# Sparse attention: value product 128 columns wide, head weights as products of their own, probability transposes split around the last projections

**Trace summary.** How to read it: one execution, slowest core, us unless ns; L and a number is a source line. 1 busy time by engine, 2 the same in 40 slices (tenths; PEclk the granted TensorE clock), 3 DMA queues, 4 the chain that set the end, 5 groups by cost and what they waited for, 6 DMA issues and landing times. The chain is left out here.

```text
span 569.6 us, 12885 instructions
## 1 busy us (share of the span) xinstructions
PE 460.7 (81%) x3030; PEld 379.2 (67%) x3030; DVE 416.6 (73%) x1641; ACT 356.8 (63%) x1088; POOL 302.0 (53%) x332
## 2 busy tenths in 40 slices
PE   2899985389999968889988999999773498888881
PEld 1788974389999855556665666666552387777771
DVE  4788874958888813988888888888875866766761
ACT  2567751267778717888888878888731266666550
POOL 4454340264444155767667667665500267777772
PEclk9989995599999989999999999999955599999997
DMA  9912232033333310011111111110010032222220
GB/s 278 329 40 78 57 78 57 1 90 100 96 99 95 71 33 10 9 29 31 28 30 34 33 29 46 28 28 21 19 39 20 1 87 71 82 69 75 72 63 4
DMA packets 46083, 35.08 MB, mean 62 GB/s; under 512 B 14341, under 2 KB 41096, under 8 KB 46040
## 3 DMA queue, kind: packets, MB, share of 16 engines
q1 hardware_dynamic: 40024, 19.85, 12.1%
q0 software_dynamic: 6016, 14.75, 10.0%
HBM read 21.27 MB, written 13.76 MB: 62 GB/s over the span
## 5 line engine op out<-in xcount | busy, mean ns | idle before, releaser
L394 POOL DMA_INDIRECT xg<-rows,gidx x78 | 76.3, 978 | 63.9 <-DVE yo L1104 39.2
L588 PE MATMUL ps<-xgT,w 128*128 128x128 f32 x624 | 85.5, 280 | 3.4 <-ACT xgT L777 3.0
L599 PE MATMUL ps<-w,hT 128*128 128x128 f32 x624 | 82.6, 275 | 0.1
L588 PEld LDWEIGHTS ps<-xgT,w 128*128 128x128 f32 x624 | 75.6, 191 | 8.6 <-ACT xgT L777 4.9
L599 PEld LDWEIGHTS ps<-w,hT 128*128 128x128 f32 x624 | 75.9, 192 | 0.5 <-ACT hT L783 0.5
L1083 DVE TENSOR_SCALAR hT<-ps,w 128x128 f32<-128x128 f32 x156 | 47.4, 345 | 27.2 <-PE ps L588 21.8
L619 PE MATMUL ps<-xbT,WB 128*128 128x256 f32 x224 | 60.5, 401 | 7.8 <-ACT iq L828 3.9
L774 ACT ACTIVATE w<-WE 128x512 f32 x78 | 48.2, 618 | 22.1 <-issue 9.0
L619 PEld LDWEIGHTS ps<-xbT,WB 128*128 128x128 f32 x224 | 39.5, 193 | 20.3 <-ACT iq L828 10.1
L1225 DVE MATCH_REPLACE8 wk<-m,wk 128x256 f32<-128x256 f32 x128 | 51.4, 408 | 0.1
L783 ACT ACTIVATE hT<-ps,w 128x128 f32<-128x128 f32 x156 | 48.1, 362 | 1.3 <-PE ps L588 0.8
(11 more groups left out here) (160 smaller groups left out, 1082.5 us busy)
## 6 DMA issues: line engine op xcount, KB each, us to landing
WE<-w_experts SPq DMA_DIRECT2D x1, 4096.0 KB, 14.7
rows<-xf SPq DMA_DIRECT2D x32, 128.0 KB, 1.9
rows<-X SPq DMA_DIRECT2D x32, 128.0 KB, 1.9
x<-yo SPq DMA_DIRECT2D x39, 64.0 KB, 1.6
X<-x SPq DMA_DIRECT2D x4, 512.0 KB, 6.1
xg<-rows,gidx POOLq DMA_INDIRECT x78, 2.9
WB<-w_idx SPq DMA_DIRECT2D x1, 640.0 KB
out<-yo,sidx POOLq DMA_INDIRECT x39, 2.3
```

Source lines behind the costliest of these rows:

```text
L394: pool.indirect_dma_start(xg[j % G_RING][:, :], None, rows_dram[n], bass.IndirectOffsetOnAxis(ap=gidx[:, j:j + 1], axis=0)).then_inc(f["g" ...
L588: mm = pe.matmul(bank[r + 2 * (k // 2)][:, k % 2 * P:(k % 2 + 1) * P], w1[r][:, k * P:(k + 1) * P], xgT[r][:, :], start=True, stop=True)
L599: mm = pe.matmul(bank[4 + r][:, 0:D], hT[r][:, k, :], w2[r][:, k * D:(k + 1) * D], start=(k == 0), stop=(k == FC - 1))
```

**Old kernel.**

| | before |
|---|---|
| time, median of 3 | 573.24 us (571.2 to 573.89) |
| profiled execution | 571.41 us |
| its span in the profile | 569.6 us |
| TensorE busy | 460.7 us (81%) |
| VectorE busy | 416.6 us (73%) |
| ScalarE busy | 356.8 us (63%) |
| GpSimd busy | 302.0 us (53%) |
| mean granted TensorE clock | 0.921 |

**Computes.**

```python
# L0_attn_b_ref: B, S, D = 16, 256, 128; 4 index heads of 64; TOP_K 32
qkv = x @ w_qkv.T + b_qkv
Q, K, V = jnp.split(qkv, 3, axis=-1)
Q, K = (_rope(Q), _rope(K))
iq = (x @ w_iq.T + b_iq).reshape(B, S, IDX_HEADS, IDX_DIM)
ik = x @ w_ik.T + b_ik
iw = x @ w_iw.T + b_iw                                  # 4 head weights per token
head_scores = jax.nn.relu(jnp.einsum('bqhd,bkd->bhqk', iq, ik))
index_scores = jnp.einsum('bhqk,bqh->bqk', head_scores, iw)
_, top_idx = jax.lax.top_k(index_scores, k)
...
logits = jnp.einsum('bqd,bkd->bqk', Q, K) * scale + attn_bias
attn = jax.nn.softmax(logits, axis=-1)
attn_out = jnp.einsum('bqk,bkd->bqd', attn, V)
return attn_out @ w_o.T + b_o
```

**Modification.** The head weights leave the value product: they become a product of their own (one bias row of 8 columns, and 4 columns for each chunk), after the second half of the transposes, into a free part of bank 5, with a tile `iw`, a copy by ScalarE and a semaphore `iwe` of their own. The value product is 128 wide and both chunks go to bank 3. The transposes of the probabilities of chunk 0 stay ahead of the last projections, those of chunk 1 move behind them. GpSimd computes the inverse deviations ahead of the gather of a step instead of behind it. PSUM is declared as eight tensors instead of one.

```diff
-        ps = ctx.enter_context(nc.psum_tensor("ps", [P, 8, 512], F32))
-        bank = [ps[:, i, :] for i in range(8)]
+        bank = [ctx.enter_context(nc.psum_tensor(f"bank{i}", [P, 512], F32)) for i in range(8)]
...
-        vb = [sb(f"vb{i}", [P, C, VW]) for i in range(2)]
+        vb = [sb(f"vb{i}", [P, C, D]) for i in range(2)]
+        iw = [sb(f"iw{i}", [P, C, IDX_HEADS]) for i in range(2)]
...
@@ GpSimd
+            inverse_std(-1)
             for s in range(B + 2):
                 b, r = s, s % 2
-                inverse_std(s - 1)
                 if b < B:
...
                     add_heads(b, r, 1)
+                inverse_std(s)
                 if b + 3 < B:
                     gather_x(b + 3)
-            inverse_std(B + 1)
...
@@ TensorE
                             for c in range(C):
-                                to = bank[3 + 2 * c][:, S:S + VW]
-                                pe.matmul(to, ones[0:1, :], vo_row[:, :], start=True, stop=False)
-                                mm = pe.matmul(to, xbT[r][:, c * P:(c + 1) * P], WVO[:, :], start=False, stop=True)
+                                pe.matmul(to[:, c * D:(c + 1) * D], ones[0:1, :], vo_row[:, :], start=True, stop=False)
+                                mm = pe.matmul(to[:, c * D:(c + 1) * D], xbT[r][:, c * P:(c + 1) * P], WVO[:, :],
+                                               start=False, stop=True)
...
+                def turn_probabilities(b, r, c):
+                    pe.wait_ge(b_["exp"], C * b + c + 1)
+                    for k in range(C):
+                        mm = pe.transpose(bank[4][:, c * S + k * P:c * S + (k + 1) * P], pr[r][:, c, k * P:(k + 1) * P], ident)
+                    return mm
...
                     after(pe, b_["prT"], b)
-                    for c in range(C):
-                        pe.wait_ge(b_["exp"], C * b + c + 1)
-                        for k in range(C):
-                            mm = pe.transpose(bank[4][:, c * S + k * P:c * S + (k + 1) * P], pr[r][:, c, k * P:(k + 1) * P], ident)
-                    mm.then_inc(b_["PT"], 1)
+                    turn_probabilities(b, r, 0)
                 if st.on(0, B):
                     project(3)
+                if st.on(2, B):
+                    turn_probabilities(b, r, 1).then_inc(b_["PT"], 1)
+                if st.on(0, B):
+                    b, r = st.item(0), st.slot(0, 2)
+                    pe.matmul(bank[5][:, S:S + C * IDX_HEADS], ones[0:1, :], rowc[:, 0:C * IDX_HEADS], start=True, stop=False)
+                    for c in range(C):
+                        mm = pe.matmul(bank[5][:, S + c * IDX_HEADS:S + (c + 1) * IDX_HEADS], xbT[r][:, c * P:(c + 1) * P],
+                                       WB[:, 9 * D:9 * D + IDX_HEADS], start=False, stop=(c == C - 1))
+                    mm.then_inc(b_["pj"], 1)
...
@@ ScalarE
                         else:
                             after(act, b_["PV"], C * (b - 1))
-                            after(act, b_["wk"], C * (b - 1))
-                            act.activation(vb[r][:, :, :], ps[:, 3:6:2, S:S + VW], ACT.Copy).then_inc(b_["pje"], 1)
+                            act.activation(vb[r][:, :, :], src.rearrange("p (c d) -> p c d", c=C), ACT.Copy).then_inc(b_["pje"], 1)
...
                     projected(3)
+                    act.wait_ge(b_["pj"], 5 * (b + 1))
+                    after(act, b_["wk"], C * (b - 1))
+                    act.activation(iw[r][:, :, :],
+                                   bank[5][:, S:S + C * IDX_HEADS].rearrange("p (c h) -> p c h", c=C),
+                                   ACT.Copy).then_inc(b_["iwe"], 1)
...
                         if c == 0:
                             after(act, b_["hs"], C * (b - 1))
-                            act.wait_ge(b_["pje"], 8 * (b + 1))
+                            act.wait_ge(b_["iwe"], b + 1)
```

More of the change, by code:

```diff
@@ L31 @@
 KEEP_ROUTE, KEEP_GATHER = 32, 60
-VW = D + IDX_HEADS
 MAGIC = 1.5 * 2.0**23
@@ L145, in build @@
         WB = sb("WB", [P, 10 * D])
-        WVO = sb("WVO", [P, VW])
+        WVO = sb("WVO", [P, D])
         bout_bc = sb("bout_bc", [P, D])
         bo_row = sb("bo_row", [1, D])
-        vo_row = sb("vo_row", [1, VW])
-        rowc = sb("rowc", [1, C * E])
+        vo_row = sb("vo_row", [1, D])
+        rowc = sb("rowc", [1, C * (IDX_HEADS + E)])
         far = sb("far", [P, 1])
@@ L271, in build @@
         b_ = {k: sem(f"b_{k}") for k in
-              ("wvo", "row", "vo", "st", "mv", "ve", "rs", "nb", "xb", "T", "xbT", "pj", "pje", "rp", "qr",
+              ("wvo", "row", "vo", "iwe", "st", "mv", "ve", "rs", "nb", "xb", "T", "xbT", "pj", "pje", "rp", "qr",
                "idx", "rel", "prt", "hs", "s1", "wk", "v", "pen", "S", "ttr", "exp", "PT", "prT", "PV",
@@ L306, in _ @@
             sp.dma_start(WR[:, :], w_router).then_inc(ld_w, 16)
-            sp.dma_start(vo_row[:, D:VW], b_iw).then_inc(ld_w, 16)
             for c in range(C):
-                sp.dma_start(rowc[:, c * E:(c + 1) * E], b_r).then_inc(ld_w, 16)
+                sp.dma_start(rowc[:, c * IDX_HEADS:(c + 1) * IDX_HEADS], b_iw).then_inc(ld_w, 16)
+                sp.dma_start(rowc[:, C * IDX_HEADS + c * E:C * IDX_HEADS + (c + 1) * E], b_r).then_inc(ld_w, 16)
             sp.dma_start(WB[:, :], w_idx).then_inc(ld_wb, 16)
@@ L370, in _ @@
                     b, r = st.item(1), st.slot(1, 2)
-                    pool.wait_ge(ld_w, 80)
+                    pool.wait_ge(ld_w, 96)
                     pool.wait_ge(a_pt, b + 1)
@@ L404, in _ @@
             pool.wait_ge(b_["row"], 1)
-            pool.tensor_tensor(vo_row[:, 0:D], vo_row[:, 0:D], bo_row[:, :], ALU.add).then_inc(b_["vo"], 1)
+            pool.tensor_tensor(vo_row[:, :], vo_row[:, :], bo_row[:, :], ALU.add).then_inc(b_["vo"], 1)
             route_pool(0)
@@ L472, in router @@
                 after(pe, t["lg"], b)
-                pe.matmul(where, ones[0:1, :], rowc[:, :], start=True, stop=False)
+                pe.matmul(where, ones[0:1, :], rowc[:, C * IDX_HEADS:], start=True, stop=False)
                 for c in range(C):
@@ L515, in _ @@
                 if st.base == 6:
-                    pe.wait_ge(ld_w, 80)
+                    pe.wait_ge(ld_w, 96)
                 if st.on(6, B):
@@ L641, in _ @@
                     pe.wait_ge(b_["xb"], b + 1)
-                    after(pe, b_["pje"], 8 * b)
+                    after(pe, b_["iwe"], b)
                     after(pe, tails[1]["xfT"], b - 3)
@@ L672, in _ @@
                         for k in range(C):
-                            mm = pe.matmul(bank[7][:, c * D:(c + 1) * D], prT[r][:, c, k * P:(k + 1) * P], vb[r][:, k, 0:D],
+                            mm = pe.matmul(bank[7][:, c * D:(c + 1) * D], prT[r][:, c, k * P:(k + 1) * P], vb[r][:, k, :],
                                            start=(k == 0), stop=(k == C - 1))
@@ L685, in _ @@
                 if st.on(3, B):
-                    pe.wait_ge(b_["pje"], 8 * (st.item(0) + 1) if st.on(0, B) else 8 * B)
+                    pe.wait_ge(b_["iwe"], st.item(0) + 1 if st.on(0, B) else B)
                     turn_xf(1, st.item(3), st.slot(3, 2), bank[5][:, 0:S])
@@ L755, in route_scalar @@
                     act.wait_ge(b_["wvo"], 1)
-                    act.activation(vo_row[:, 0:D], bank[3][0:1, 0:D], ACT.Copy).then_inc(b_["row"], 1)
-                    act.activation(WVO[:, 0:D], bank[4][:, 0:D], ACT.Copy)
-                    act.activation(WVO[:, D:VW], WB[:, 9 * D:9 * D + IDX_HEADS], ACT.Copy).then_inc(b_["vo"], 1)
+                    act.activation(vo_row[:, :], bank[3][0:1, 0:D], ACT.Copy).then_inc(b_["row"], 1)
+                    act.activation(WVO[:, :], bank[4][:, 0:D], ACT.Copy).then_inc(b_["vo"], 1)
                 act.wait_ge(rt["slots"], 5 * n + 1)
@@ L819, in projected @@
                 def projected(pair):
-                    act.wait_ge(b_["pj"], 4 * b + pair + 1)
+                    act.wait_ge(b_["pj"], 5 * b + pair + 1)
                     for i in (2 * pair, 2 * pair + 1):
@@ L870, in _ @@
                             ins = act.activation(part[r][:, c, h, :], rel[r][:, c, h, :], ACT.Copy,
-                                                 scale=vb[r][:, c, D + h:D + h + 1])
+                                                 scale=iw[r][:, c, h:h + 1])
                         ins.then_inc(b_["prt"], 1)
@@ L1183, in _ @@
                         dve.wait_ge(b_["hs"], C * b + c + 1)
-                        dve.scalar_tensor_tensor(wk[r][:, c, :], rel[r][:, c, 2, :], vb[r][:, c, D + 2:D + 3], head_sum[r][:, c, :],
+                        dve.scalar_tensor_tensor(wk[r][:, c, :], rel[r][:, c, 2, :], iw[r][:, c, 2:3], head_sum[r][:, c, :],
                                                  ALU.mult, ALU.add).then_inc(b_["s1"], 1)
@@ L1187, in _ @@
                         dve.wait_ge(b_["s1"], C * b + c + 1)
-                        dve.scalar_tensor_tensor(wk[r][:, c, :], rel[r][:, c, 3, :], vb[r][:, c, D + 3:D + 4], wk[r][:, c, :],
```

(1 more changed line is left out.)

**Forecast.** The prediction took ScalarE, waiting on TensorE's stretch before the value copy, to bound sparse attention. About 0.35 us plus 0.16 to 0.2 us made 0.5 us a step, 7 us over 14 steps: 579 us, 80% between 572.5 and 584.5.

**After the run.** Change in run time: +2.5%.

| | before | after |
|---|---|---|
| time, median of 10 | 572.19 us (570.79 to 574.58) | 586.15 us (583.01 to 589.84) |
| profiled execution, and its span | 571.41 us, 569.6 us | 589.08 us, 587.3 us |
| TensorE busy | 460.7 us | 480.1 us |
| VectorE busy | 416.6 us | 426.2 us |
| ScalarE busy | 356.8 us | 358.3 us |

The kernel before was timed again beside the changed one, so its median is of more runs here. The kernel became slower: ratio 1.0247, 95% interval 1.0216 to 1.0277, or 14.0 us. The profiled execution of after is one of its slower ones, 2.9 us above the median; its last 3 us should not be explained as if every run had them.

The account below looks back on a forecast made before the run.

Parts of the forecast that it names:

- 0.93 + 0.1 - 0.4 - 0.3: TensorE ahead of ScalarE's value copy in sparse attention: added and saved times, together reaching that copy about 0.35 us later.
- this stretch is where the step is set: Sparse attention: TensorE's transposes, last projections and product with the values hold up ScalarE's value copy; ScalarE idles 16.3 us behind them.
- the narrower value products would save 0.4 us: TensorE's four value products: 128 instead of 132 columns, at 0.29 us each instead of 0.40, save 0.4 us.
- the split saves about 0.3 us: TensorE's transposes of the probabilities: projecting while the second exponential runs saves about 0.3 us a step.
- the copy of the probabilities can hide the narrow products: After the second transposes: head-weight products can run behind the copy of the turned probabilities, 0.60 us and hand-overs.
- 0.1 us for the exposed part: The copy of the turned probabilities, formerly hidden behind the value products: 0.1 us added to TensorE's way to the value copy.
- the narrow products cost 0.93 us: TensorE's one-row product and two narrow ones for the head weights: 0.93 us, read from the router's same trio.
- the head weights' copy on ScalarE adds 0.16 to 0.2 us: ScalarE in each sparse attention step: one more small copy, 0.16 to 0.2 us, lying in the cycle.
- the forecast of 0.5 us a step: Sparse attention cycle: TensorE's delay and ScalarE's extra copy together add 0.5 us a step, 7 us over 14 full steps.
- GpSimd's new order counts for nothing: Inverse deviations ahead of the gather: VectorE's wait shrinks, but ScalarE doesn't wait for its item, so nothing is counted.

Follow-up runs that it names:

- the first four experiments: Transposes split, narrow products without that split, GpSimd's order, each alone, and bias products side by side; timed with the kernel before at 573.78 us: 581.77, 589.02, 573.09, 565.85 us.

**Why the prediction was right and wrong.**

**The side was right, the size too small.** Forecast were 579 us, 572.5 to 584.5; measured were 586.15 us against 572.19 us before. The main cause of the loss is the stretch of TensorE's work from the first transposes of the probabilities to the product with the values. ScalarE's value copy waits for that product, and from the value copy to the next first transposes both kernels take the same 8.7 us. The stretch, up to the value copy, grew from 3.97 to 4.64 us, and a step from 12.68 to 13.34 us at full clock: 9.4 of the 14.0 us over 14 full steps. Two branches fill it: the three narrow products for the head weights (0.78 us), and the copy of the turned probabilities (0.60 us), which starts only after the second transposes. With the split alone the kernel took 581.8 us, with the narrow products alone 589.0 us, with both 586.15 us. With the narrow products moved into TensorE's wait for the exponentials, and no split, it took 574.85 us. In the forecast the stretch grew by 0.33 us (0.93 + 0.1 - 0.4 - 0.3); measured were 0.67 us (0.78 + 0.09 - 0.02 - 0.18, in the same order: the narrow products, what is exposed of the copy, the value products, the split with the second transposes taken back in).

**That this stretch is where the step is set: right.** The growth of a step is found in it to the hundredth: the stretch grew by 0.67 us, the step by 0.66 us.

**That the narrower value products would save 0.4 us: wrong, and this is the step that failed.** The prediction took 0.26 us for a 128-column product from four that follow one another with 128-row weights (up to the modelled end of the last; from start to start it is 0.98 us, 0.25 each), and allowed 0.29 us. The value products alternate with one-row bias products, and took 0.41 us each after the change, 0.42 us before it. The four together saved 0.02 us, 5.3 us less over 14 steps than the forecast had. With the two bias products put side by side, at the old width, the four fell from 1.59 to 1.20 us and the kernel from 573.8 to 565.9 us. The neighbour sets the price, not the four columns. The Trainium skill, "TensorE: Matmul & The Clock Gate", section "Step-by-step: what each phase is for", says that a weight load's time follows its columns and not its rows. The trace agrees: the load of a one-row pair takes 0.29 us and that of a 128-row pair 0.30 us, both with 128 columns, so the one-row product isn't a cheap one.

**That the split saves about 0.3 us and the copy of the probabilities can hide the narrow products: half right.** The split saved 0.49 us ahead of the value products, more than forecast. But the second transposes, moved into the stretch, took 0.31 us back, and the copy that they release was exposed: with the split alone TensorE idled 0.69 us for it. The forecast added 0.1 us for the exposed part. As the narrow products stood beside the copy, what the copy cost was seen only with the narrow products left out.

**That the narrow products cost 0.93 us: right mechanism, 0.78 us measured.** The 0.93 us was a like trio of the router, read up to the modelled end of its last product; from start to start the new trio is shorter, and only starts count in a row of products.

**That the head weights' copy on ScalarE adds 0.16 to 0.2 us: wrong.** It lasts 0.17 us and adds nothing, since ScalarE takes up the index scores of the second chunk 3.40 us after the value copy starts in both kernels (TensorE begins them 2.24 us after it). This error pulled the sum up: without it the forecast for a step would have been 0.35 us against 0.67 us measured. That the forecast of 0.5 us a step came within 0.17 us is luck: this error and the 0.15 us too much for the narrow products made up for most of the 0.38 us by which the value products were misjudged.

**That GpSimd's new order counts for nothing: right.** Alone it gave 573.1 us against 573.8 us.

**What was left out: the clock and the first steps.** The growth of 0.67 us over 14 full steps makes 9.4 us, and the narrow products in the first two steps, which have no probabilities to turn, about 1.6 us more (two times 0.78 us, an estimate): 11 of 14 us. The mean granted clock was 0.9155 over the 12 executions of the changed kernel whose clock is known, against 0.9206 over 13 of the kernel before that were timed with the first four experiments. Among the former the time goes from 583.0 us at 0.924 to 589.8 us at 0.906, 0.38 us for each thousandth, so the lower mean makes about 2 us; this is an estimate from executions that differ by chance, no run held the clock fixed. The account isn't exact: worked out in the same way, the split alone would lose some 12 us (9.4 for its steps, 2.5 for its mean clock of 0.914), and 8 to 10 us were measured. So the 0.67 us a step is shown, and how the other 4.6 us divide stays open.

In the profiled execution of the changed kernel the clock was at half for 6.8 us in the first step, and for 6.8 and 3.4 us in the middle of the loop. Ahead of all three TensorE had been busy but for waits of about 1 us or less; the only longer wait, 4.2 to 4.4 us for the first item, is in both kernels and has a stretch at half clock of its own. The Trainium skill, "TensorE: Matmul & The Clock Gate", section "What's actually happening", gives the two levels of 1.2 and 2.4 GHz; the rows agree, with granted clocks of 0.50 and 1.00 in stretches of 1 us. What brings on the stretches in the loop stays open. They aren't bound to the added products: with only GpSimd's order changed, which cost no time, the profiled execution had two of 3.4 us in the loop, and with the narrow products moved into the wait it had none.

**What to carry to other kernels.**

Price a product by rows that have its own neighbours: the same width cost 0.25 us among its like and 0.41 us in turn with one-row products, and grouping the one-row products was worth 7 to 8 us here, where narrowing the value products saved 0.02 us a step. Before an operation is moved to take away a wait, look at what it releases: moving the second transposes saved 0.49 us of waiting and exposed a copy that had been free. Work that must be added belongs where the engine waits anyway; the same three products cost 15 us behind the value products and about 2.6 us (574.85 against 572.25) ahead of the exponentials' hand-over. And two branches that end together must be tested together, since leaving out the narrow products gave back only 4.4 of 14.0 us, and leaving out the split lost 2.9 us more.

**What the runs showed of the hardware that was not expected.**

Products of a one-row and of 128-row weights in turn came 0.41 to 0.42 us apart at 128 and at 132 columns; two one-row products in a row came 0.33 us apart and two 128-row products 0.28 us apart at 132 columns, and four 128-row products 0.25 us apart at 128 columns, all at a granted clock of 1.00.

VectorE's weighted head sum took 1.47 us in place of 0.48 us where it ran beside GpSimd's addition of the rotated queries and keys. Timeline of the kernel after:

```profile
386.55 1.27 POOL L456 TENSOR_TENSOR qr<-qk 128x512 f32<-128x512 f32 x1
386.62 1.47 DVE L1197 SCALAR_TENSOR_TENSOR wk<-rel,iw,head_sum 128x256 f32<-128x256 f32 x1 [0.43 <-POOL head_sum L434]
...
388.23 0.73 POOL L434 TENSOR_TENSOR head_sum<-part 128x256 f32<-128x256 f32 x1 [0.41 <-ACT part L883]
...
388.99 0.48 DVE L1197 SCALAR_TENSOR_TENSOR wk<-rel,iw,head_sum 128x256 f32<-128x256 f32 x1 [0.90 <-POOL head_sum L434]
```

The first of the two operations overlaps GpSimd's and lasts 1 us longer than the second, which has the same shape. Over the whole kernel their mean went from 629 to 964 ns, or 20.1 to 30.9 us in all, which is more than VectorE's whole added 9.6 us of busy time. It cost nothing here, for VectorE then waited another 0.90 us for the second head sum. In the kernel before the overlap was shorter in most steps: there an operation that overlapped GpSimd's addition by 0.50 us lasted 0.78 us, one by 0.32 us lasted 0.59 us, and one by 0.20 us lasted 0.47 us, no longer than without. So beyond some 0.2 us it lasts the overlap and 0.28 us more. The Trainium skill, "GPSIMD Engine Reference", section "1. Specifications", says that GpSimd's way to the on-chip memory is shared with VectorE and contended when a VectorE instruction has two inputs there; the rows fit that.
